# Soft-attention label transfer over 480 pairs: where VectorE takes the lower part, and how the test features are scaled

**Trace summary.** How to read it: one execution, slowest core, us unless ns; L and a number is a source line. 1 busy time by engine, 2 the same in 40 slices (tenths; PEclk the granted TensorE clock), 3 DMA queues, 4 the chain that set the end, 5 groups by cost and what they waited for, 6 DMA issues and landing times.

```text
span 2769.0 us, 59766 instructions
## 1 busy us (share of the span) xinstructions
PE 2684.9 (97%) x15694; PEld 2204.8 (80%) x15694; DVE 2470.3 (89%) x5463; ACT 2104.3 (76%) x4887; POOL 1963.1 (71%) x1216
## 2 busy tenths in 40 slices
PE   3999999999999999999999999999999999999996
PEld 2888888888888888888888888888888888888885
DVE  3998998999989998899989989899899998999896
ACT  4777777777777777777777777777777777777775
POOL 5676766767677676776767667676776767777675
PEclk9999999999999999999999999999999999999998
DMA  6766667676666766677666676766667676776764
GB/s 224 195 187 195 176 181 211 181 196 178 187 184 179 194 183 198 177 202 196 188 190 180 185 203 182 197 178 188 181 180 193 187 196 177 198 201 186 194 178 129
DMA packets 245972, 520.08 MB, mean 188 GB/s; under 512 B 40808, under 2 KB 175696, under 8 KB 245561
## 3 DMA queue, kind: packets, MB, share of 16 engines
q1 hardware_dynamic: 245561, 515.55, 66.9%
HBM read 511.93 MB, written 3.51 MB: 186 GB/s over the span
## 4 chain that ended last, share of the span: by engine, by line
PE 85%; issue 6%; DVE 4%; POOL 2%; DMA 1%; ACT 1%; DVEq 0%; SPq 0%; POOLq 0%; ACTq 0%
PE banks L730 81%; PE banks L714 4%; DVE te_both L592 2%; POOL tsc_all L464 1%; DVE junk L611 1%; ACT hi_all L370 1%; DMA labd<-lab_down 1%; DMA raw_all<-L_conv_train_labels 0%; DVE lo_all L585 0%; PE banks L740 0%; DVE banks L576 0%; DMA rkb<-rkd 0%; DVE num L611 0%; ACT banks L382 0%; DVEq L609 0%
## 5 line engine op out<-in xcount | busy, mean ns | idle before, releaser
L382 ACT ACTIVATE banks<-banks 121x484 f32<-121x484 f32 x1920 | 1078.8, 562 | 577.0 <-PE banks L730 573.4
L730 PE MATMUL banks<-hi_all,te_hi 128*121 128x484 f32 x3840 | 1478.3, 385 | 34.9 <-POOL te_lo L474 22.5
L730 PE MATMUL banks<-lo_all,te_hi 128*121 128x484 f32 x3840 | 1471.5, 383 | 0.0
L611 DVE CUSTOM_DVE_ANT_0 junk<-banks,labb 121x484 bf16<-121x484 f32 x1920 | 1231.0, 654 | 180.1 <-ACT banks L382 142.1
L458 POOL TENSOR_TENSOR sumsq<-sq_all 128x484 f32<-128x484 f32 x496 | 627.3, 1265 | 759.4 <-ACT sq_all L363 736.2
L730 PE MATMUL banks<-hi_all,te_lo 128*121 128x484 f32 x3840 | 1152.1, 381 | 0.0
L464 POOL TENSOR_TENSOR tsc_all<-raw_all,rkb 128x968 f32<-128x968 f32 x483 | 1141.9, 2364 | 10.1 <-DMA rkb<-rkd 10.1
L585 DVE TENSOR_TENSOR lo_all<-tsc_all,hi_all 128x968 fp32r<-128x968 f32 x482 | 861.6, 1788 | 57.7 <-ACT hi_all L370 53.4
L730 PEld LDWEIGHTS banks<-hi_all,te_hi 128*121 128x121 f32 x3840 | 700.6, 182 | 199.4 <-issue 44.7
L730 PEld LDWEIGHTS banks<-hi_all,te_lo 128*121 128x121 f32 x3840 | 700.9, 183 | 144.6
L730 PEld LDWEIGHTS banks<-lo_all,te_hi 128*121 128x121 f32 x3840 | 701.0, 183 | 139.1
(11 more groups left out here) (52 smaller groups left out, 557.3 us busy)
## 6 DMA issues: line engine op xcount, KB each, us to landing
raw_all<-L_conv_train_feats SPq DMA_DIRECT2D x500, 484.0 KB, 7.5
rkb<-rkd SPq DMA_DIRECT2D x484, 242.0 KB, 7.4
labb<-labd SPq DMA_DIRECT2D x482, 228.8 KB
te_both<-L_conv_test_feat SPq DMA_DIRECT2D x17, 484.0 KB, 8.3
te_both<-L_conv_train_labels SPq DMA_DIRECT2D x32, 226.9 KB, 9.5
te_rkb<-rkd SPq DMA_DIRECT2D x17, 242.0 KB, 8.0
rkd<-rk_rows SPq DMA_DIRECT2D x256, 2.8 KB
one<-quotd SPq DMA_DIRECT2D x68, 58.6 KB
```

The costliest lines, as they stand in the source:

```text
L382: act.activation(bank, bank, ACT.Exp, accum_out=column(den, par, s, t)).then_inc(exped, 1)
L611: dve.tensor_tensor_reduce(out=junk[t][:, :], in0=s_bank[(s * JT + t) % BANKS], in1=labb[s % LAB][:, :], scale=1.0, scalar=0.0, op0=ALU.mu ...
L730: mm = pe.matmul(s_bank[(s * JT + t) % BANKS], te_part(te, par, c, t), part[s % PART][:, c, :], start=(k == 0), stop=(k == 5))
```

**Old kernel.**

| | before |
|---|---|
| time, median of 3 runs (lowest to highest) | 2770.59 us (2770.45 to 2771.0) |
| profiled execution's own time | 2770.78 us |
| its span in the trace | 2769.0 us |
| granted TensorE clock, mean | 0.996 of full |
| TensorE matmul busy | 2684.9 us (97%) |
| TensorE weight load busy | 2204.8 us (80%) |
| VectorE busy | 2470.3 us (89%) |
| ScalarE busy | 2104.3 us (76%) |
| GpSimd busy | 1963.1 us (71%) |

**Computes.**

```python
# NMEM, NSEQ, C, WF, HF = 30, 16, 256, 22, 22; labels and result 88 x 88; ALPHA = 20; softmax_temp = 50
tr = tr / jnp.sqrt(jnp.einsum('bij,bij->bj', tr, tr))[:, None, :]      # (16, 256, 30*484)
te = te / jnp.sqrt(jnp.einsum('bij,bij->bj', te, te))[:, None, :]      # (16, 256, 484)
sim = jnp.einsum('bij,bik->bjk', te, tr)
sim = sim.reshape(nseq, p2, nmem, p2).transpose(2, 0, 1, 3)
labels_down = _bilinear(train_labels, (wf, hf)).reshape(nmem, nseq, p2)
p = jax.nn.softmax(softmax_temp * sim, axis=3)
pmt_down = jnp.einsum('mnij,mnj->mni', p, labels_down).reshape(nmem, nseq, wf, hf)
pmt = _bilinear(pmt_down, (wl, hl))
mean = jnp.mean(pmt, axis=0, keepdims=True)
std = jnp.std(pmt, axis=0, ddof=1, keepdims=True)
certainty = jnp.exp(ALPHA / (1.0 + std ** 2) - ALPHA)
return certainty * mean + test_scores
```

**Change tried.** VectorE's `take_rest` of a slot moves from behind the third weighted sum to behind the first. GpSimd now begins each slot with a wait for that `take_rest`, before its `add` and `scale`. `scale` works 4 pairs ahead (3 before), `round_up` 3 ahead (2 before), with four buffers of the upper part (3 before); the root rows are spread 5 ahead (4 before), and are kept one slot earlier. The test features are no longer scaled by four halves that read root, features and temperature from SBUF: ScalarE writes root times temperature to a PSUM bank (`heat_test`), and VectorE multiplies twice, 484 wide, by that bank. The weighted sum's unused product goes to its own PSUM bank, and not to an SBUF tile. The first step of the inverse root writes to PSUM. GpSimd adds the one ahead of the reciprocal (before: VectorE), and the split of the test features on GpSimd is done in two halves in two slots. Some once-a-sequence steps stand in other slots.

```diff
-PART = 3
+HI = 4
+LO = 3
-SCALE = 3
-ROUND = 2
-SPREAD = 4
+SCALE = 4
+ROUND = 3
+REST = 2
+SPREAD = 5
...
+        te_bank = psum[1][:, 3, 0:PIX]
...  SyncE
-                    if u == 0:
-                        sp.wait_ge(mulled, q + SCALE)
-                        keep_roots(n2 * (TWO // U) + b, b % 2, 7 if i == 2 else U)
+                    sp.wait_ge(mulled, q + (SPREAD - RK + 1))
...
-                    sp.wait_ge(mulled, q + 1)
                     spread(s + SPREAD, (s + SPREAD) // U)
...
+                    if u == U - 1:
+                        sp.wait_ge(mulled, q + 1)
+                        keep_roots(n2 * (TWO // U) + (b + 1), (b + 1) % 2, 7 if i == 1 else U)
...  ScalarE
+            def heat_test(n):
+                act.wait_ge(evened, n + 1)
+                act.wait_ge(te_rkb_in, n * 16 + 16)
+                act.wait_ge(const_in, 48)
+                act.activation(te_bank, te_rkb[:, :], ACT.Copy, scale=tempc[:, 0:1]).then_inc(te_heated, 1)
...
+                        if i == 2 and u == 4:
+                            heat_test(n + 1)
...  GpSimd
-            def rest_test(n, par):
+            def rest_test(n, par, c):
...
+                    pool.wait_ge(mixed, done + 7)
+                    pool.tensor_tensor(spreads[:, :], spreads[:, :], ones[:, :], ALU.add).then_inc(mixed, 1)
...
+                    pool.wait_ge(rest, q + (REST + 1))
                     add(q + SQUARE, s + SQUARE, n2 * (TWO // U))
                     scale(q + SCALE, s + SCALE, n2 * (TWO // RK) + ((s + SCALE) // RK + 1))
...
-                    if i == 3 and u == 1:
-                        rest_test(n + 1, 1 - par)
-                    if i == 3 and u == 5:
+                    if i == 3 and u in (1, 2):
+                        rest_test(n + 1, 1 - par, u - 1)
...
+                    if i == 4 and u == 1:
                         finish(n)
...  VectorE
-                dve.tensor_scalar(bits, n_sum.bitcast(I32), 1, None, ALU.arith_shift_right).then_inc(root, 1)
+                dve.tensor_scalar(n_y.bitcast(I32), n_sum.bitcast(I32), 1, None, ALU.arith_shift_right).then_inc(root, 1)
...
-            def scale_test(n, c, half):
-                if c == 0 and half == 0:
-                    dve.wait_ge(te_rkb_in, n * 16 + 16)
-                at = slice(half * (PIX // 2), (half + 1) * (PIX // 2))
-                dve.scalar_tensor_tensor(out=te_sc[:, c, at], in0=te_raw[:, c, at], scalar=tempc[:, 0:1], in1=te_rkb[:, at],
-                                         op0=ALU.mult, op1=ALU.mult).then_inc(te_scaled, 1)
+            def scale_test(n, c):
+                if c == 0:
+                    dve.wait_ge(te_heated, n + 1)
+                dve.tensor_tensor(te_sc[:, c, :], te_raw[:, c, :], te_bank, ALU.mult).then_inc(te_scaled, 1)
...
-                dve.tensor_tensor_reduce(out=junk[t][:, :], in0=s_bank[(s * JT + t) % BANKS], in1=labb[s % LAB][:, :], scale=1.0, scalar=0.0,
+                dve.tensor_tensor_reduce(out=s_bank[(s * JT + t) % BANKS], in0=s_bank[(s * JT + t) % BANKS], in1=labb[s % LAB][:, :], scale=1.0, scalar=0.0,
...
-                dve.tensor_scalar(inverse[:, :], spreads[:, 2:2 + HL], 1.0, None, ALU.add).then_inc(inverted, 1)
-                dve.wait_ge(inverted, n * 2 + 3)
-                dve.reciprocal(inverse[:, :], inverse[:, :]).then_inc(inverted, 1)
+                dve.reciprocal(inverse[:, :], spreads[:, 2:2 + HL]).then_inc(inverted, 1)
...
-                            if t == 2:
-                                take_rest(q + ROUND, s + ROUND)
+                            if t == 0:
+                                take_rest(q + REST, s + REST)
```

More of the change, by code:

```diff
@@ L52 @@
 MAPS_DONE = 160
-MIX = 8
+MIX = 9
 def upsampling():
@@ L105, in build @@
         tsc = [tsc_all[:, s] for s in range(TSC)]
[L106 to L109, removed]
+        hi_all = sb("hi_all", [P, HI * CC * PIX], F32R)
+        lo_all = sb("lo_all", [P, LO * CC * PIX], F32R)
+        hi, lo = ([part[:, s * CC * PIX:(s + 1) * CC * PIX].rearrange("p (c k) -> p c k", c=CC) for s in range(many)]
+                  for part, many in ((hi_all, HI), (lo_all, LO)))
         te_both = sb("te_both", [P, 2, CC, PIX])
@@ L131, in build @@
         labd = nc.dram_tensor("labd", (2, NMEM, PIX), F32, kind="Internal").ap()
-        junk = [sb(f"junk{t}", [JP, PIX], BF16) for t in range(JT)]
         den = sb("den", [JP, 2, JT * NMEM])
@@ L160, in build @@
         means = sb("means", [WL, GX * UPS])
+        ones = sb("ones", [WL, GX * UPS])
         inverse = sb("inverse", [WL, HL])
@@ L179, in build @@
             sem(k) for k in ("squared", "added", "normed", "root", "mulled", "rounded", "rest"))
-        te_squared, te_added, te_scaled, te_rounded, te_ready = (
-            sem(k) for k in ("te_squared", "te_added", "te_scaled", "te_rounded", "te_ready"))
+        te_squared, te_added, te_heated, te_scaled, te_rounded, te_ready = (
+            sem(k) for k in ("te_squared", "te_added", "te_heated", "te_scaled", "te_rounded", "te_ready"))
         scored, exped, summed = sem("scored"), sem("exped"), sem("summed")
@@ L295, in _ @@
             for q in range(SPREAD):
+                if q >= RK:
+                    sp.wait_ge(mulled, q - RK + 1)
                 spread(q, 0)
+            keep_roots(1, 1, U)
             with sp.Fori(0, NSEQ // 2) as n2:
@@ L316, in _ @@
                     load(s + RAW, (s + RAW) % NMEM, (n2 * 2 + (s + RAW) // NMEM) % NSEQ)
+                    if u == U - 1:
+                        sp.wait_ge(mulled, q + 1)
+                        keep_roots(n2 * (TWO // U) + (b + 1), (b + 1) % 2, 7 if i == 1 else U)
                     if i == 0 and u == 1:
-                        sp.wait_ge(te_ready, n + 1)
+                        sp.wait_ge(te_ready, n * CC + CC)
                         sp.dma_start(te_raw, te_v[(n + 1) % NSEQ]).then_inc(te_in, 16)
                     if i == 3 and u == 3:
-                        sp.wait_ge(te_ready, n + 2)
+                        sp.wait_ge(te_ready, n * CC + 2 * CC)
                         labels_of(lab_later, (n + 1) % NSEQ)
@@ L334, in _ @@
                         load_scores(n)
-                    if i == 4 and u == 1:
+                    if i == 4 and u == 3:
                         keep_result(n)
@@ L353, in _ @@
                 sp.wait_ge(labb_in[q % LAB], (q // LAB + 1) * 16)
+            sp.wait_ge(rk_out, (PAIRS // U + 2) * 64)
             sp.wait_ge(out_done, (NSEQ + 2) * 16)
@@ L367, in round_up @@
                 act.wait_ge(mulled, q + 1)
-                if not isinstance(q, int) or q >= PART:
-                    act.wait_ge(scored, q * JT + (SCORED0 - JT * (PART - 1)))
-                act.copy(hi[s % PART], tsc[s % TSC]).then_inc(rounded, 1)
+                if not isinstance(q, int) or q >= HI:
+                    act.wait_ge(scored, q * JT + (SCORED0 - JT * (HI - 1)))
+                act.copy(hi[s % HI], tsc[s % TSC]).then_inc(rounded, 1)
             def column(of, par, s, t):
@@ L386, in square_test @@
                 act.activation(te_sc, te_raw, ACT.Square).then_inc(te_squared, 1)
+            def heat_test(n):
[3 more added lines that the diff above has]
+                act.activation(te_bank, te_rkb[:, :], ACT.Copy, scale=tempc[:, 0:1]).then_inc(te_heated, 1)
             def round_test(n, par):
-                act.wait_ge(te_scaled, n * 2 * CC + 2 * CC)
+                act.wait_ge(te_scaled, n * CC + CC)
                 act.copy(te_hi[:, par * (CC * PIX):(par + 1) * (CC * PIX)], te_sc.rearrange("p c k -> p (c k)")).then_inc(te_rounded, 1)
@@ L397, in certify @@
             def certify(n):
-                act.wait_ge(inverted, n * 2 + 4)
+                act.wait_ge(inverted, n + 2)
                 act.wait_ge(blended, n * 2 + 2)
@@ L406, in _ @@
                 square(q, q, 1)
+            heat_test(0)
             round_test(0, 0)
@@ L426, in sequences @@
                             even(n)
+                        if i == 2 and u == 4:
+                            heat_test(n + 1)
                         if i == 3 and u == 0:
                             round_test(n + 1, 1 - par)
-                        if i == 3 and u == 3:
+                        if i == 3 and u == 5:
                             certify(n)
@@ L444, in _ @@
             pool.memset(lines[:, :, :], 0.0).then_inc(inited, 1)
+            pool.memset(ones[:, :], 1.0).then_inc(inited, 1)
             pool.wait_ge(inited, 3)
@@ L469, in add_test @@
                 pool.tensor_tensor(te_ss[:, :], te_sc[:, 0, :], te_sc[:, 1, :], ALU.add).then_inc(te_added, 1)
-            def rest_test(n, par):
[L472 to L475, removed]
+            def rest_test(n, par, c):
+                if c == 0:
+                    pool.wait_ge(te_rounded, n + 1)
+                at = slice((par * CC + c) * PIX, (par * CC + c + 1) * PIX)
+                pool.tensor_tensor(te_lo[:, at], te_sc[:, c, :], te_hi[:, at].bitcast(F32), ALU.subtract).then_inc(te_ready, 1)
```

(66 more changed lines are left out.)

**Predicted.** The prediction took TensorE to bound the loop, with about 33 us of standstill to give back. Summed: 2,770.6 - 27 (loop) - 2.5 (start) - 1 (end) = 2,740 us, range 2,730 to 2,766 us.

**Outcome.** The kernel now needs 0.79% less time.

| | before | after |
|---|---|---|
| time, median (lowest to highest) | 2770.77 us (2770.45 to 2771.0) | 2748.77 us (2748.28 to 2749.52) |
| ratio, 95% interval | | 0.9921 (0.9904 to 0.9938) |
| profiled execution's own time, span | 2770.78, 2769.0 us | 2748.28, 2746.1 us |
| VectorE busy | 2470.3 us (89%) | 2130.8 us (78%) |
| GpSimd busy | 1963.1 us (71%) | 1894.6 us (69%) |

The kernel is 22.0 us faster, 0.8%. VectorE lost 340 us of work, 0.7 us in each of the 480 slots, and the time fell by 22: VectorE's work was not what set the end, its lateness at some places was.

The account below looks back on a forecast made before the run.

Parts of the forecast that it names:

- TensorE stands still where VectorE falls behind, after the test scalings: In the loop, after four test scalings of 1,544 ns each, TensorE waits up to 1.0 us for a weighted sum's bank.
- two multiplications of a sequence: On VectorE, two multiplications by a PSUM bank, 1.5 us together, replace four scalings of 6.2 us a sequence.
- VectorE gained 0.7 us a slot: In each slot VectorE gains some 0.7 us, the lower part no longer running beside GpSimd, and stops being late.
- TensorE is the limit in the loop, at 1.317 us a group: In the loop TensorE is the limit: 1,920 groups of six matmuls, 1.317 us each, make 2,529 us.
- All of the 33 us between the sum of the matmuls and the loop's length is stand-still, and 27 us of it come back: First to last score matmul: 2,690 us against 2,656 us of accounted time; about 33 us idle TensorE, 27 us recovered.
- The hole at a channel sum: In the loop, once-a-body sums over the channels leave TensorE holes of some 1.5 us each, 118 us in all.
- The start gets 2.5 us shorter: At the start TensorE waits 22.5 us for split test features; a shorter scaling ahead saves 2 to 3 us.
- The end gets 1 us shorter: At the kernel's end, time should shorten by about 1 us.
- GpSimd comes late behind its new wait, the way to a slower kernel: GpSimd late in four slots a sequence, TensorE losing 0.7 us more each time: 2,815 us; chance of slower 0.07.

**Why the prediction came out as it did.**

**The main cause of the 22 us.** Once in each of the 16 sequences VectorE was held up by the scaling of the test features, 3.8 us in one slot and 2.2 us in the next, and TensorE, the limit of the loop, then stood still twice: 0.35 us for the lower part of the next pair and 0.7 us for a PSUM bank. Over the whole program the holes of TensorE outside the start and the channel sums were 22.5 us before and 1.0 us after, 21.5 us less, of a gain of 22.0. Put alone into the kernel before, the scaling through a PSUM bank gives 20.0 us of it (2750.3 against 2770.3 us), although it takes only 39 us of VectorE's work away. The rest of the change, with the old scaling kept, reaches nearly the same (2751.5 us), and so the two parts don't add up: each removes the same holes.

**TensorE stands still where VectorE falls behind, after the test scalings: right.** The forecast told of the wait for a bank there and not of the one for the lower part. It also had the sizes of the work right: two multiplications of a sequence take 1.3 us (1.5 said), and VectorE gained 0.7 us a slot. But it took the two as the cause together, and each is enough; nearly all of the 0.7 us a slot lay where TensorE wasn't waiting.

**How the second part does it.** The lower part and the old scaling read two inputs from SBUF, and take longer where they begin within an addition or scaling of GpSimd. Behind the third weighted sum, 417 of the 482 lower parts began so, and in the changed kernel 70 (mean 1,788 and 1,309 ns). Without GpSimd's wait it is 111: in 279 slots it is then GpSimd's addition that begins within the lower part, and takes 1.91 us on average, where it takes 1.23 in the changed kernel. The old scaling, kept in the changed kernel, gains too: its four instructions took 3.5 us a sequence, and 1.9 us when GpSimd's wait was taken out as well, where the kernel before needed 6.0. That the place is what counts was shown on the changed kernel with the old scaling and without GpSimd's wait, by moving this one instruction back behind the third sum: 2777.3 us against 2751.0 us.

With bursts of 6.8 us on VectorE put back the changed kernel took 2759.2 us, 10.5 us more than without them, about half of what bursts of 6.0 us cost before (20.0 us). How much of the difference is VectorE's slack wasn't separated, since the bursts also brought the mean of the lower part from 1,309 to 1,577 ns.

The Trainium skill, page "SBUF — State Buffer", section "Who interferes with whom", states that a VectorE instruction with two inputs in SBUF contends with GpSimd's reads, by a lock and not by sharing, and that one with at most one SBUF input, outside the two-port modes, doesn't. The traces agree: in the changed kernel all 34 multiplications with one input in PSUM ran beside GpSimd's scaling of a pair, and none took over 0.66 us (mean 651 ns), while the scaling with both inputs in SBUF had means of 569, 943, 1,544 and 1,602 ns in four kernels.

**TensorE is the limit in the loop, at 1.317 us a group: right.** The pace is the same after, and the chain that ended last is now almost only TensorE (97% where it was 85%).

**All of the 33 us between the sum of the matmuls and the loop's length is stand-still, and 27 us of it come back: too much.** This is the term of the sum that was too large, and most of the miss. Some 10 us of the 33 are not waits for VectorE: 7.8 us are holes of 0.1 us behind the channel sums, nearly the same after (7.6), and 2.2 us the first matmuls. The hole at a channel sum had been priced at 1.5 us, without the longer distance that follows it. What could be given back was 22.5 us, and nearly all of it was. The loop shortened by 23.6 us.

**The start gets 2.5 us shorter: wrong, it is 0.7 us longer.** The scaling is indeed shorter (1.9 us with ScalarE's step, in place of 5.5), but TensorE waits for the lower part of the test features on GpSimd, and GpSimd comes to it only after three pair scalings. These now run beside VectorE's first lower parts, which start 3.5 us sooner, and end at 50.5 us where it was 49.9. From the timeline of the changed kernel's start:

```profile
42.94 7.52 POOL L482 TENSOR_TENSOR tsc_all<-raw_all,rkb 128x968 f32<-128x968 f32 x3 [10.45 <-DMA rkb<-rkd]
...
46.24 5.25 DVE L612 TENSOR_TENSOR lo_all<-tsc_all,hi_all 128x968 fp32r<-128x968 f32 x2 [2.05 <-ACT hi_all L377]
...
50.43 3.29 POOL L493 TENSOR_TENSOR te_lo<-te_both,te_hi 128x484 fp32r<-128x484 f32 x2
```

**The end gets 1 us shorter: no,** it is 25.6 us from the last matmul's start to the end of the span in both. One addition went from VectorE to GpSimd, and stays in the same chain.

**GpSimd comes late behind its new wait, the way to a slower kernel: it doesn't.** It waits 796 us for VectorE's lower part in all, and TensorE's holes outside the start and the channel sums are 1.0 us in all. The wait was also not needed: without it the kernel takes 2750.2 us.

**The sum.** The forecast 2,740 us was 9 us too low: some 3.5 us in the loop, 3 at the start, 1 at the end, and about 1 between the profiled spans and the medians.

**Left open:** why the longer look-ahead with the lower part behind the third sum is slower than the kernel before (2777.3 against 2770.7 us). The lower part takes 2,039 ns there, where it took 1,788, and begins within a GpSimd addition or scaling 431 times in 482, where it was 417; that the look-ahead moves GpSimd's work onto it is argued, not shown. Open too is whether the lower part behind the first sum would be enough without the longer look-ahead.

**What to carry to other kernels.**

Here an engine that was 89% busy beside the one that was the limit cost time only where it was late: look for the once-a-stage burst behind which the limiting engine stands still, and price a change by those holes, not by the busy time it removes (39 us less work gave 20 us here, 340 us less gave 22). When two edits both cure the same lateness, their gains don't add up, and only running each alone shows it. What VectorE and GpSimd cost depends on whether they meet and which of them starts first: one input in PSUM, or another place in the slot, is worth trying before the work itself is cut.

**What was not expected of the hardware.**

VectorE can be held off by several GpSimd instructions in a row, not only by one. In the changed kernel with the old scaling and without GpSimd's wait, GpSimd's and then VectorE's timeline at one place:

```profile
1295.76 1.62 POOL L489 TENSOR_TENSOR prods<-one,other 110x660 f32<-110x660 f32 x1
1297.34 1.23 POOL L466 TENSOR_TENSOR sumsq<-sq_all 128x484 f32<-128x484 f32 x1
1298.52 2.29 POOL L472 TENSOR_TENSOR tsc_all<-raw_all,rkb 128x968 f32<-128x968 f32 x1
...
1309.50 2.10 POOL L466 TENSOR_TENSOR sumsq<-sq_all 128x484 f32<-128x484 f32 x1 [3.83 <-ACT sq_all L370]
```
```profile
1296.54 5.30 DVE L601 TENSOR_TENSOR lo_all<-tsc_all,hi_all 128x968 fp32r<-128x968 f32 x1
...
1309.33 1.16 DVE L601 TENSOR_TENSOR lo_all<-tsc_all,hi_all 128x968 fp32r<-128x968 f32 x1
```

The lower part at 1296.54, which takes 1.16 us when nothing is beside it, takes 5.30 us: it starts within the first of three GpSimd instructions and ends 1.03 us after the third. The three take 1.62, 1.23 and 2.29 us, as long as the same instructions in the changed kernel, where GpSimd waits (medians 1.61, 1.23 and 2.28 us). This comes once in each of the 16 sequences in the two kernels with the lower part behind the first sum and without GpSimd's wait, at 5.24 to 5.55 us each time.

At 1309.33 it is the other way round: VectorE starts 0.17 us before GpSimd and takes 1.16 us, and GpSimd's addition takes 2.10 us in place of 1.23. The engine that started first kept its pace.

TensorE's first score matmul behind each of the 80 sets of channel sums inside the loop is followed by a distance 0.1 us over the pace, 7.6 to 7.8 us in every one of the eight kernels. Why, no run shows.
